# Order of a pipelined first stage: where a weight tile's scaling, a small power and a turned product stand

## The chip, the cores and the metric

The kernel runs on one core of a Trainium2 chip. The metric is device time in microseconds (us) of one launch. The core has TensorE (PE, matrix products), VectorE (DVE), ScalarE (ACT), GpSimd (POOL) and SyncE (SP, which issues DMAs). Each executes its own instruction stream in order; the streams meet through semaphores.

## The reference

A small two-layer network over 2048 rows of 512 numbers. Each of its four steps adds a gated term to x. Only the first step's stage is touched:

```python
x = x + tanh(g_xattn[0]) * L0_xattn(layernorm(x), token_ids, ctx, ctx, ctx)
#   expert e of a row = token_id // 6250, limited to 3; C = ctx[e], 512 x 512
#   g = silu(h @ C.T);  u = h @ C.T;  y = (g * u) @ C.T
x = x + tanh(g_ffn[0]) * L0_ffn(layernorm(x), w_gate, w_up, w_down)   # block-quantized MLP, width 2048
x = x + tanh(g_xattn[1]) * L1_xattn(layernorm(x), ctx, ctx, gamma)    # 8 heads
x = x + tanh(g_ffn[1]) * L1_ffn(layernorm(x), ...)                    # 64 routed experts, 6 per row, and a shared one
```

The layernorm takes the row's mean m and variance v and gives (x - m) / sqrt(v + 1e-5). Gate and up of the first expert step are the same product, since both are given ctx; it is called z below. Before the second step its weights (three 2048 x 512 matrices) are quantized: in blocks of 32, by the block's largest exponent, to a tiny float format.

## The kernel before, in words

The first stage does two things side by side. It sorts the rows by expert into SLOTS = 19 slots of 128 rows (three more than 16, as an expert's last slot may be partly filled) and computes y for each slot; and it quantizes and turns the NT = 16 weight tiles (128 x 1536: a part of gate, up and down) for the second step. The slots' loop variable is j; the tiles' is n. TILED (L319) names the slots in which a tile is handled: all but 6, 12 and 18; tile_at(j) (L315) gives the tile.

Work on a slot: GpSimd gathers its rows by an indirect DMA into hin (gather, L674). ScalarE takes the mean and variance into hmv (measure, L1837; for the first four slots VectorE does it). GpSimd's deviation (L679) adds EPS, raises to the power -0.5 and multiplies by minus the mean: three instructions on 128 x 1, L683 to L685, into hrs. ScalarE's normal_h (L1800) applies them. TensorE turns the rows (turn_h, L1427), ScalarE copies them to hT (ht, L1808), TensorE multiplies by the expert's matrix (z, L1438; four k-steps of 128 x 512 f32, each two matmul instructions) into bank 2 or 3. ScalarE computes silu (L1813), VectorE multiplies silu by z (product, L1002) into prod, TensorE turns prod (turn_a, L1447) into bank 1, ScalarE copies it (at, L1818), TensorE multiplies again (y, L1454), ScalarE scales and copies y (L1823), and GpSimd scatters it to HBM (scatter, L706). The expert of a slot is not known beforehand: expert(j) (L1434) reads it into a register of TensorE and the matmuls address the matrix by it.

Work on a tile: SP loads it (load_w, L526; a buffer of two tiles, so the load of n+3 waits until GpSimd is done with n+1). VectorE takes the largest magnitude of each block of 32 (top, L963) and makes powers of two from it (scales, L969 and L972). GpSimd multiplies the tile by the inverse (normal, L691, 128 x 1536 f32). ScalarE squares the result (square, L1829). VectorE rounds with two three-operand instructions (push, L978; pull, L984), limits (L987) and multiplies back (L990). SP turns the tile by DMA (L543, L545).

The order is written out by hand in each engine's loop over j. In slot j:

- TensorE (L1474): z(j+1), turn_a(j), turn_h(j+2), y(j).
- ScalarE (L1857): silu(j+1), at(j), ht(j+2), square(n+1), y copy(j), normal_h(j+3), measure(j+4).
- VectorE (L1015): scales(n+1), top(n+2), product(j+1), push(n), pull(n).
- GpSimd (L709): deviation(j+3), normal(n+1), scatter(j-1), gather(j+5).
- SP (L549): a load of part of x (j = 1 to 8), load_w(n+3), turn_w(n).

`own.link` makes an engine wait for the instruction just issued. `need` is a wait that is left out while its value is not positive. After the 19 slots the y rows are read back from HBM and added to x, and the second step begins.

Of the kernel before, what the change touches and what calls it, by code (L numbers as in the profile page):

```python
# [13 lines left out]
ALU = mybir.AluOpType  # L14
ACT = mybir.ActivationFunctionType
# [3 lines left out]
D = 512  # L19
# [3 lines left out]
KD = D // P  # L23
EPS = 1e-5
# [3 lines left out]
SLOTS = NT + E0 - 1  # L28
# [28 lines left out]
def need(eng, sem, value):  # L57

    if isinstance(value, int) and value <= 0:
        return  # L60
    eng.wait_ge(sem, value)
# [36 lines left out]
def build(nc, x, ids, ctx, g_xattn, g_ffn, w_gate, w_up, w_down, gamma, gate_w, bias,  # L98
# [9 lines left out]
    with ExitStack() as st:  # L108
        def sb(name, shape, dt=F32):
            return st.enter_context(nc.sbuf_tensor(name, shape, dt))  # L110

        def sem(name):
            return st.enter_context(nc.semaphore(name))
# [3 lines left out]
        def steps(eng, name):  # L117

            if name not in chains:
                chains[name] = Steps(eng, sem(f"{name}_steps"))  # L120
            chains[name].eng = eng
            return chains[name]
# [10 lines left out]
        neg_half = sb("neg_half", [P, 1])  # L133
# [14 lines left out]
        def arena(cols, dt=F32):  # L148

            a = whole[0][:, used[0]:used[0] + cols]  # L150
            used[0] += cols
            assert used[0] <= whole[0].shape[1], used[0]
            return a if dt is F32 else a.bitcast(dt)
# [8 lines left out]
        def bank(n, m=1):  # L162
            return PS[:, 512 * n:512 * (n + m)]
# [13 lines left out]
        h_stats, h_rstd, h_ready = sem("h_stats"), sem("h_rstd"), sem("h_ready")  # L177
        h_turned, ht_out, z_done, sil_ready = sem("h_turned"), sem("ht_out"), sem("z_done"), sem("sil_ready")
        a_ready, a_turned, at_out, y_done, y_out = (sem(n) for n in ("a_ready", "a_turned", "at_out", "y_done", "y_out"))
# [9 lines left out]
        HR = 5  # L189
        hin = arena(HR * D).rearrange("p (r d) -> p r d", r=HR)  # L190
# [11 lines left out]
        unread_h = arena(D // 2, BF16)  # L202
        centre_h = arena(2)
        hmv = arena(4 * 2).rearrange("p (r n) -> p r n", r=4)
        hrs = arena(4 * 2).rearrange("p (r n) -> p r n", r=4)
# [38 lines left out]
        def blocks(a, n=BLK):  # L244
            return a.rearrange("p (b n) -> p b n", n=n)

        def spread(a, n=BLK):
            return a.unsqueeze(2).to_broadcast([a.shape[0], a.shape[1], n])
# [66 lines left out]
        def tile_at(j):  # L315

            return j - j // 6
# [143 lines left out]
        both = arena(2 * E1)[0:CAP].rearrange("p (h e) -> p h e", h=2)  # L461
# [18 lines left out]
        def rest_of(a):  # L480

            return a[:, D:SW].rearrange("p (q c) -> p q c", q=2)
# [40 lines left out]
        with nc.Block() as block:  # L523
# [129 lines left out]
            def _(pool):  # L653
                own = steps(pool, "pool")
# [24 lines left out]
                def deviation(j):  # L679

                    r = j % 4
                    pool.wait_ge(h_stats, j + 1)
                    own.link(pool.tensor_scalar(hrs[:, r, 0:1], hmv[:, r, 1:2], EPS, None, ALU.add))  # L683
                    own.link(pool.tensor_tensor(hrs[:, r, 0:1], hrs[:, r, 0:1], neg_half[:, 0:1], ALU.pow))
                    pool.tensor_scalar(hrs[:, r, 1:2], hmv[:, r, 0:1], hrs[:, r, 0:1], -1.0, ALU.mult, ALU.mult).then_inc(h_rstd, 1)  # L685

                def normal(n):

                    pool.wait_ge(winv_ready, n + 1)
                    need(pool, wu_ready, n - 1)  # L690
                    pool.tensor_tensor(blocks(wy[:, n % 2, :]), blocks(wraw[:, n % 2, :]), spread(winv[:, n % 4, :]),  # L691
                                       ALU.mult).then_inc(wy_ready, 1)
# [14 lines left out]
                                            ysb[:, j % 2, :], None).then_inc(y_stored[j % 2], 16)  # L707

                for j in range(SLOTS):  # L709
                    if j + 3 < SLOTS:  # L710
                        deviation(j + 3)
                    if j == SLOTS - 1:
                        scatter(j - 1)
                    if j in TILED and tile_at(j) + 1 < NT:
                        normal(tile_at(j) + 1)
                    if 0 < j < SLOTS - 1:
                        scatter(j - 1)
                    if j + HR < SLOTS:
                        gather(j + HR)
# [96 lines left out]
                for s in range(STEPS4):  # L816
# [3 lines left out]
                    for h in range(2):  # L820
                        last = pool.tensor_tensor(prob[s % 4][:, h, :], prob[s % 4][:, h, :],  # L821
                                                  rec[:, s % 4, h:h + 1].to_broadcast([P, D]), ALU.mult)
# [578 lines left out]
            def _(pe):  # L1401
# [18 lines left out]
                for i in range(NT):  # L1420
                    last = pe.matmul(bank(3)[:, 0:3 * SLOTS], at_row[:, i, :], picks[:, i].rearrange("p n j -> p (n j)"),
                                     start=(i == 0), stop=(i == NT - 1))
# [11 lines left out]
                def expert(j):  # L1434

                    return pe.value_load(whose[0:1, j:j + 1], min_val=0, max_val=E0 - 1)

                def z(j, e):  # L1438
                    pe.wait_ge(ht_out, j + 1)
                    need(pe, a_ready, j - 1)  # L1440
                    for k in range(KD):
                        last = pe.matmul(bank(2 + j % 2), hT[:, j % 2, k * P:(k + 1) * P],  # L1442
                                         CT[:, bass.ds(e, 1), k, :].rearrange("p a s -> p (a s)"),
                                         start=(k == 0), stop=(k == KD - 1))
                    last.then_inc(z_done, 1)

                def turn_a(j):  # L1447
                    pe.wait_ge(a_ready, j + 1)
                    need(pe, at_out, j)
                    for k in range(KD):  # L1450
                        last = pe.transpose(bank(1)[:, k * P:(k + 1) * P], prod[:, j % 2, k * P:(k + 1) * P], ident[:, :])
                    last.then_inc(a_turned, 1)
# [16 lines left out]
                pe.wait_ge(ct_out, NT)  # L1469
                unread(2)  # L1470
                turn_h(0)
                z(0, expert(0))
                turn_h(1)
                for j in range(SLOTS):  # L1474
                    if j + 1 < SLOTS:
                        z(j + 1, expert(j + 1))
                    turn_a(j)
                    if j + 2 < SLOTS:
                        turn_h(j + 2)
                    y(j, expert(j))  # L1480
# [312 lines left out]
            def _(act):  # L1793
                own = steps(act, "act")
# [5 lines left out]
                def normal_h(j):  # L1800
                    r = j % 4
                    act.wait_ge(h_rstd, j + 1)
                    act.activation(hin[:, j % HR, :], hin[:, j % HR, :], ACT.Identity, scale=hrs[:, r, 0:1], bias=hrs[:, r, 1:2]).then_inc(h_ready, 1)

                def ht(j):
# [9 lines left out]
                def at(j):  # L1815
                    act.wait_ge(a_turned, j + 1)
                    need(act, y_done, j - 1)
                    act.activation(aT[:, j % 2, :], bank(1), ACT.Copy).then_inc(at_out, 1)  # L1818
# [12 lines left out]
                def mean_and_variance(row, both, unread_out, centre):  # L1831

                    own.link(act.activation(unread_out, row, ACT.Copy, scale=1.0 / D, accum_out=both[:, 0:1]))
                    own.link(act.activation(centre[:, 0:1], both[:, 0:1], ACT.Copy, scale=D ** -0.5))
                    return act.activation(unread_out, row, ACT.Square, scale=-D ** -0.5, bias=centre[:, 0:1], accum_out=both[:, 1:2])

                def measure(j):  # L1837

                    act.wait_ge(h_in[j % HR], 16 * (j // HR) + 16)
                    act.wait_ge(h_stats, j)  # L1840
                    need(act, h_rstd, j - 3)
                    mean_and_variance(hin[:, j % HR, :], hmv[:, j % 4, :], unread_h, centre_h).then_inc(h_stats, 1)

                act.wait_ge(g_in, 48)
                own.link(act.activation(tgate[:, 0:4], gates[:, :], ACT.Tanh))
# [9 lines left out]
                normal_h(2)  # L1855
                square(0)
                for j in range(SLOTS):  # L1857
                    if j + 1 < SLOTS:
                        silu(j + 1)
                    at(j)  # L1860
                    if j + 2 < SLOTS:
                        ht(j + 2)
                    if j in TILED and tile_at(j) + 1 < NT:
                        square(tile_at(j) + 1)
                    y(j)
                    if j + 3 < SLOTS:
                        normal_h(j + 3)
                    if j + 4 < SLOTS:
                        measure(j + 4)
# [180 lines left out]
                for odd in range(2):  # L2050
                    last = act.activation(rest_of(ssil_l)[odd * FR:(odd + 1) * FR], tiles_of(bank(6)[0:FR, :], odd), ACT.Silu)
                last.then_inc(ssil_ready, 1)
                for odd in range(2):
                    last = act.activation(ub_l.rearrange("p (q c) -> p q c", q=2)[odd * FR:(odd + 1) * FR],
                                          tiles_of(bank(6)[FR:2 * FR, :], odd), ACT.Copy)
# [22 lines left out]
```

## Time and profile before

| | |
|---|---|
| time, median of 3 runs | 970.74 us (970.57 to 975.65) |
| profiled execution | 973.69 us, of which span 971.9 |
| TensorE busy in the span | 892.1 us (92%) |
| VectorE | 648.9 us (67%) |
| ScalarE | 416.3 us (43%) |
| GpSimd | 602.7 us (62%) |
| granted TensorE clock, mean | 0.980 |
| first z of the stage; last y | starts at 24.83 us; starts at 187.75 us |

Busy times are sums over instructions of one profiled execution, and idle time of an engine is given with what ended it. A line of the timeline gives start, duration, engine, line of the kernel, operation and tiles; where instructions of the same kind stand together it merges them (x8). ARENA, XNT, SLAB, CT and X are large regions in SBUF which hold many tiles; PS is PSUM. Starts are of more use than durations for TensorE, whose matmuls overlap.

### The profile page before, as it was taken

The page shows a single profiled execution, that of the slowest core. Times are in us where ns is not written, and L with a number is a line of the kernel's source. Part 1 is how long each engine was busy: PE and PEld are TensorE (multiplying, and loading weights), DVE is VectorE, ACT ScalarE, POOL GpSimd, SP SyncE. Part 2 cuts the span into 40 slices and gives each one's busy share as a digit, 9 for nine tenths or more (in the row PEclk, how much of TensorE's full clock was granted, in tenths as well). Part 3 has the DMA queues.
Part 4 walks back from the last instruction along what each step waited for, and adds up shares of the span by engine and source line. Part 5 has one row for each costly group of instructions (what it writes and reads, how often), then busy time and mean ns, then how long its engine had stood idle before and what let it go on. Part 6 is the DMA issues. An engine that isn't in the chain of part 4 may idle for free. (4 is left out here: it accounts for less than half of the span.)

```text
span 971.9 us, 14970 instructions
## 1 busy us (share of the span) xinstructions
PE 892.1 (92%) x5010; PEld 421.1 (43%) x5010; DVE 648.9 (67%) x1094; ACT 416.3 (43%) x971; POOL 602.7 (62%) x550
## 2 busy tenths in 40 slices
PE   5999989968999999899999999998999999999981
PEld 4444444423444434455445545334444545454430
DVE  5797988759998997788888887981333434333322
ACT  4566666315555543666666654332121212121100
POOL 4587977448999997787767761115455555555350
PEclk9999999999999999999999999998999999999996
DMA  8499774493234434410003109878999999999878
GB/s 288 119 246 255 206 189 131 99 182 55 55 55 66 68 58 93 177 63 23 23 23 100 53 29 342 326 276 263 321 331 320 334 330 329 335 322 336 263 124 207
DMA packets 130858, 180.17 MB, mean 185 GB/s; under 512 B 75312, under 2 KB 75456, under 8 KB 130400
## 3 DMA queue, kind: packets, MB, share of 16 engines
q1 hardware_dynamic: 114112, 135.43, 45.5%
q0 software_dynamic: 16672, 43.79, 19.0%
q8 instruction: 42, 0.69, 0.3%
q14 instruction: 32, 0.26, 0.1%
HBM read 130.72 MB, written 35.48 MB: 171 GB/s over the span
## 5 line engine op out<-in xcount | busy, mean ns | idle before, releaser
L821 POOL TENSOR_TENSOR ARENA<-ARENA 128x512 f32<-128x512 f32 x128 | 130.5, 1042 | 42.9 <-DVE ARENA L1135 42.8
L1498 PE MATMUL PS<-SLAB,ARENA 128*128 128x512 bf16 x512 | 116.7, 383 | 11.3 <-DVE ARENA L1062 10.4
L1933 ACT ACTIVATE ARENA<-PS,ARENA 128x512 f32<-128x512 f32 x128 | 86.6, 684 | 38.4 <-DVE ARENA L1129 38.4
L1342 DVE TENSOR_TENSOR ARENA<-PS,ARENA 128x384 f32<-128x384 f32 x48 | 26.8, 557 | 104.9 <-ACT ARENA L2033 104.9
L1357 DVE TENSOR_SCALAR ARENA<-PS,ARENA 96x512 f32<-96x512 f32 x64 | 45.0, 742 | 62.6 <-PE PS L1758 54.0
L2033 ACT ACTIVATE ARENA<-PS 128x192 f32<-128x192 f32 x48 | 15.8, 330 | 162.8 <-PE PS L1740 162.8
L854 POOL DMA_INDIRECT ARENA<-rows,idx x64 | 59.7, 933 | 39.2 <-issue 16.9
L861 POOL DMA_INDIRECT out<-ARENA,idx x32 | 45.7, 1428 | 60.8 <-DMA out<-ARENA,idx 49.9
L1498 PEld LDWEIGHTS PS<-SLAB,ARENA 128*128 128x128 bf16 x512 | 49.6, 99 | 75.9 <-issue 19.8
L1129 DVE TENSOR_REDUCE ARENA<-PS 128x2 f32<-128x1024 f32 x64 | 75.5, 1219 | 9.7 <-PE PS L1535 9.7
L1458 PE MATMUL PS<-CT,XNT 128*128 x152 | 70.2, 605 | 12.0 <-ACT XNT L1818 12.0
L861 POOL DMA_INDIRECT odd_sum<-ARENA,idx x32 | 45.6, 1424 | 47.6 <-DMA odd_sum<-ARENA,idx 45.8
L1886 ACT ACTIVATE ARENA<-PS 128x512 f32<-128x512 f32 x64 | 38.1, 596 | 84.4 <-PE PS L1498 84.4
L1442 PE MATMUL PS<-CT,ARENA 128*128 x152 | 70.2, 606 | 1.6 <-ACT ARENA L1808 1.6
L762 POOL TENSOR_TENSOR ARENA<-ARENA 128x1024 f32<-128x1024 f32 x32 | 61.5, 1921 | 16.2 <-DVE ARENA L1071 15.6
L1740 PE MATMUL PS<-SLAB,ARENA 128*32 128x384 f32 x720 | 68.8, 501 | 1.3 <-issue 1.3
L1551 PEld LDWEIGHTS PS<-ident,ARENA 128*128 128x128 f32 x512 | 54.7, 140 | 29.1 <-POOL ARENA L821 24.2
L1551 PE MATMUL PS<-ident,ARENA 128*128 128x128 f32 x512 | 64.7, 278 | 0.9 <-POOL ARENA L821 0.7
L1519 PE MATMUL PS<-SLAB,ARENA 128*128 128x512 bf16 x256 | 59.6, 384 | 6.1 <-DMA ARENA<-ARENA 4.1
L1535 PE MATMUL PS<-ARENA 64*128 64x512 f32 x256 | 64.6, 619 | 0.5 <-ACT ARENA L1933 0.3
L1564 PE MATMUL PS<-XNT,CT 128*64 128x512 f32 x256 | 61.8, 604 | 0.8 <-ACT XNT L1942 0.8
L769 POOL TENSOR_TENSOR ARENA<-ARENA 128x1024 bf16<-128x1024 fp8e4 x32 | 60.5, 1910 | 2.7 <-DVE ARENA L1076 2.7
(278 smaller groups left out, 1752.1 us busy)
## 6 DMA issues: line engine op xcount, KB each, us to landing
SLAB<-in_L_ffn_w_gate SPq DMA_DIRECT2D x30, 384.0 KB
SLAB<-in_L_ffn_w_up SPq DMA_DIRECT2D x30, 384.0 KB
X<-in_L_ffn_w_down SPq DMA_DIRECT2D x14, 768.0 KB, 21.5
SLAB<-in_L_ffn_w_down SPq DMA_DIRECT2D x10, 768.0 KB, 20.6
CT<-in_L_ffn_w_gate SPq DMA_DIRECT2D x16, 384.0 KB, 16.1
CT<-in_L_ffn_w_up SPq DMA_DIRECT2D x16, 384.0 KB, 17.8
X<-in_ctx SPq DMA_DIRECT2D x4, 1024.0 KB, 8.9
XNT<-in_L_ffn_w_gate SPq DMA_DIRECT2D x16, 256.0 KB, 2.8
```

What stands on the lines that cost most here:

```text
L762: pool.tensor_tensor(blocks(iy[:, h, :]), blocks(inter[:, par, h, :]), spread(iinv[:, h, :]), ALU.mult).then_inc(iy_ready, 1)
L821: last = pool.tensor_tensor(prob[s % 4][:, h, :], prob[s % 4][:, h, :], rec[:, s % 4, h:h + 1].to_broadcast([P, D]), ALU.mult)
L861: pool.indirect_dma_start((out, odd_sum)[e % 2], bass.IndirectOffsetOnAxis(ap=idx[0:CAP, e:e + 1], axis=0), ob[e % OR][0:CAP, :], None, co ...
L1129: dve.tensor_reduce(nmax[:, s % 4, :], bank(2 * (s % 2), 2).rearrange("p (h d) -> p h d", h=2), AX.X, ALU.max, negate=True).then_inc(max_r ...
L1442: last = pe.matmul(bank(2 + j % 2), hT[:, j % 2, k * P:(k + 1) * P], CT[:, bass.ds(e, 1), k, :].rearrange("p a s -> p (a s)"), start=(k == ...
L1458: last = pe.matmul(bank(4 + j % 2), aT[:, j % 2, k * P:(k + 1) * P], CT[:, bass.ds(e, 1), k, :].rearrange("p a s -> p (a s)"), start=(k == ...
L1498: last = pe.matmul(bank(b), QT[:, par, k * P:(k + 1) * P], w[:, k, c * D:(c + 1) * D], start=(k == 0), stop=(k == KD - 1))
L1535: last = pe.matmul(bank(2 * (s % 2) + h), qn[rows_h, i % 2, c * P:(c + 1) * P], keys4[rows_h, i % 4, :], start=True, stop=True)
L1551: last = pe.transpose(bank(turned_bank(s, h))[:, k * P:(k + 1) * P], prob[s % 4][:, h, k * P:(k + 1) * P], ident[:, :])
L1564: last = pe.matmul(bank(VBANK)[h * DH:h * DH + DH, :], CT[:, b, k, r * P + h * DH:r * P + h * DH + DH], PT[h][i % 2][:, k, :], start=(k == ...
L1740: last = pe.matmul(bank(2 + j % 2)[QW * b:QW * (b + 1), 0:2 * F1].rearrange("p (n f) -> p n f", n=2), bT[:, k, P * j + QW * b:P * j + QW * ...
L1933: last = act.activation(prob[s % 4][:, h, :], bank(2 * (s % 2) + h), ACT.Exp, bias=nmax[:, s % 4, h:h + 1], accum_out=esum[:, s % 4, h:h + 1])
```

## The change

GpSimd does normal(n+1) ahead of deviation(j+3), except in slot 0. For slots 4 and later, deviation is one instruction, the power. EPS is added by ScalarE at the end of measure, which now also stores minus the mean (the sign of the scale is turned); ScalarE makes the product of minus the mean and the power ahead of normal_h. TensorE's z(j+1) is split: two k-steps, then turn_a(j), then the other two; the expert's register is read for each half. ScalarE does at(j) ahead of silu(j+1).

```diff
 def deviation(j):
     r = j % 4
     pool.wait_ge(h_stats, j + 1)
+    if j >= 4:
+        pool.wait_ge(h_ready, j - 3)
+        pool.tensor_tensor(hrs[:, r, 0:1], hmv[:, r, 1:2], neg_half[:, 0:1], ALU.pow).then_inc(h_rstd, 1)
+        return
...
 for j in range(SLOTS):                                   # GpSimd
-    if j + 3 < SLOTS:
-        deviation(j + 3)
+    if j == 0:
+        deviation(3)
     if j == SLOTS - 1:
         scatter(j - 1)
     if j in TILED and tile_at(j) + 1 < NT:
         normal(tile_at(j) + 1)
+    if 0 < j and j + 3 < SLOTS:
+        deviation(j + 3)
     if 0 < j < SLOTS - 1:
         scatter(j - 1)
...
-def z(j, e):
-    pe.wait_ge(ht_out, j + 1)
-    need(pe, a_ready, j - 1)
-    for k in range(KD):
+def z(j, e, part):
+    if part[0] == 0:
+        pe.wait_ge(ht_out, j + 1)
+        need(pe, a_ready, j - 1)
+    for k in part:
         last = pe.matmul(bank(2 + j % 2), hT[:, j % 2, k * P:(k + 1) * P], ...)
-    last.then_inc(z_done, 1)
+    if part[-1] == KD - 1:
+        last.then_inc(z_done, 1)
...
 for j in range(SLOTS):                                   # TensorE
     if j + 1 < SLOTS:
-        z(j + 1, expert(j + 1))
+        z(j + 1, expert(j + 1), range(KD // 2))
     turn_a(j)
+    if j + 1 < SLOTS:
+        z(j + 1, expert(j + 1), range(KD // 2, KD))
     if j + 2 < SLOTS:
         turn_h(j + 2)
     y(j, expert(j))
...
 def normal_h(j):                                         # ScalarE
     r = j % 4
     act.wait_ge(h_rstd, j + 1)
+    if j >= 4:
+        own.link(act.activation(hrs[:, r, 1:2], hmv[:, r, 0:1], ACT.Copy, scale=hrs[:, r, 0:1]))
     act.activation(hin[:, j % HR, :], hin[:, j % HR, :], ACT.Identity, scale=..., bias=...)
...
 def measure(j):
     ...
-    mean_and_variance(hin[:, j % HR, :], hmv[:, j % 4, :], unread_h, centre_h).then_inc(h_stats, 1)
+    both = hmv[:, j % 4, :]
+    own.link(act.activation(unread_h, hin[:, j % HR, :], ACT.Copy, scale=-1.0 / D, accum_out=both[:, 0:1]))
+    own.link(act.activation(centre_h[:, 0:1], both[:, 0:1], ACT.Copy, scale=D ** -0.5))
+    own.link(act.activation(unread_h, hin[:, j % HR, :], ACT.Square, scale=D ** -0.5, bias=centre_h[:, 0:1],
+                   accum_out=both[:, 1:2]))
+    act.activation(both[:, 1:2], both[:, 1:2], ACT.Copy, bias=EPS).then_inc(h_stats, 1)
...
 for j in range(SLOTS):
+    at(j)
     if j + 1 < SLOTS:
         silu(j + 1)
-    at(j)
     if j + 2 < SLOTS:
         ht(j + 2)
```

## Rows read from the trace of the kernel before

**Rows 1.** Waits, 20 to 200 us: who waited for whom: us, times, longest.

```profile
ACT ARENA L1829 <- POOL XNT L691: 38.1, 14, 3.0
PE PS L1458 <- ACT XNT L1818: 12.0, 19, 0.9
DVE ARENA L963 <- DMA XNT<-in_L_ffn_w_down: 5.8, 4, 3.8
```

**Rows 2.** Timeline of slots 2 and 3: start, duration, engine, line, operation.

```profile
52.47 0.19 DVE L972 TENSOR_SCALAR ARENA<-ARENA 128x48 int16<-128x48 int16 x1
53.47 2.76 POOL L691 TENSOR_TENSOR XNT<-XNT,ARENA 128x1536 f32<-128x1536 f32 x1
54.83 3.01 DVE L978 SCALAR_TENSOR_TENSOR ARENA<-ARENA,XNT 128x1536 f32<-128x1536 bf16 x1
56.26 1.48 ACT L1829 ACTIVATE ARENA<-XNT 128x1536 bf16<-128x1536 f32 x1 [2.68 <-POOL XNT L691]
56.40 2.42 POOL L706 DMA_INDIRECT gain<-ARENA  x1 [0.17 <-issue]
56.76 3.60 PE L1442 MATMUL PS<-CT,ARENA 128*128 x8
57.65 0.67 ACT L1823 ACTIVATE ARENA<-PS,tgate 128x512 f32<-128x512 f32 x1
57.88 1.76 DVE L984 SCALAR_TENSOR_TENSOR ARENA<-ARENA 128x1536 bf16<-128x1536 bf16 x1
59.12 1.37 POOL L676 DMA_INDIRECT ARENA<-in_x,ARENA  x1 [0.30 <-issue]
59.66 0.21 ACT L1834 ACTIVATE ARENA<-ARENA 128x1 f32<-128x1 f32 x1
59.67 0.56 DVE L987 TENSOR_SCALAR ARENA<-ARENA 128x1536 bf16<-128x1536 bf16 x1
59.90 0.72 ACT L1835 ACTIVATE ARENA<-ARENA 128x512 bf16<-128x512 f32 x1
60.19 0.60 PE L1451 MATMUL PS<-ident,XNT 128*128 128x128 f32 x4
60.26 0.96 DVE L990 TENSOR_TENSOR ARENA<-ARENA 128x1536 bf16<-128x1536 bf16 x1
60.62 0.58 ACT L1813 ACTIVATE ARENA<-PS 128x512 f32<-128x512 f32 x1
60.63 0.60 PE L1431 MATMUL PS<-ident,ARENA 128*128 128x128 f32 x4
60.80 0.57 POOL L683 TENSOR_SCALAR ARENA<-ARENA 128x1 f32<-128x1 f32 x1 [0.31 <-ACT ARENA L1835]
61.10 0.58 ACT L1818 ACTIVATE XNT<-PS 128x512 f32<-128x512 f32 x1
61.38 0.19 DVE L972 TENSOR_SCALAR ARENA<-ARENA 128x48 int16<-128x48 int16 x1
61.46 0.57 POOL L684 TENSOR_TENSOR ARENA<-ARENA,neg_half 128x1 f32<-128x1 f32 x1
62.36 2.76 POOL L691 TENSOR_TENSOR XNT<-XNT,ARENA 128x1536 f32<-128x1536 f32 x1
```

**Rows 3.** Timeline: starts of y(0), y(3) and y(18), and the copy of y(18).

```profile
36.45 3.70 PE L1458 MATMUL PS<-CT,XNT 128*128 x8 [0.39 <-ACT XNT L1818]
...
61.82 3.70 PE L1458 MATMUL PS<-CT,XNT 128*128 x8 [0.59 <-ACT XNT L1818]
...
187.75 3.69 PE L1458 MATMUL PS<-CT,XNT 128*128 x8 [0.91 <-ACT XNT L1818]
...
191.49 0.69 ACT L1823 ACTIVATE ARENA<-PS,tgate 128x512 f32<-128x512 f32 x1 [3.87 <-PE PS L1458]
```

**Rows 4.** Timeline: a push beside no normal, and a scatter beside no push.

```profile
73.93 1.75 DVE L978 SCALAR_TENSOR_TENSOR ARENA<-ARENA,XNT 128x1536 f32<-128x1536 bf16 x1
...
89.23 1.10 POOL L706 DMA_INDIRECT gain<-ARENA  x1 [0.17 <-issue]
```

More of the change, by code:

```diff
@@ L1471, in _ @@
                 turn_h(0)
-                z(0, expert(0))
+                z(0, expert(0), range(KD))
                 turn_h(1)
```

## The prediction

> **What bounds the kernel now.** I read the table of waits of the first stage first, then the timeline slot by slot, then the two ends of the stage. The change touches only the stage of 19 slots, roughly 25 to 192 us. From that stage's last store on, everything is started by waits on it, so whatever the stage gains should reach the end unshortened.
>
> TensorE waits 12.0 us there, in 19 waits of at most 0.9 us, all ahead of y(j) (L1458) and all for ScalarE's copy of the turned product, at(j) at L1818 [rows 1]. The issue chain of a slot is z at 56.76, turn_a at 60.19 (3.43 later), turn_h at 60.63 (0.44 later) [rows 2], then y at 61.82, after 0.59 idle [rows 3]. Without an idle time a slot would be 3.43 + 0.44 + 0.44 + 3.43 = 7.74 us. The real ones: y(0) starts at 36.45 and y(18) at 187.75 [rows 3], 151.3 us for 18 steps, 8.4 on average, of which the last is a short one (5.04; no z and no turn_h in it).
>
> A slot such as the one in the timeline lasts 8.89 us, and what closes that is not TensorE but a loop over ScalarE and GpSimd [rows 2]: GpSimd's normal (53.47) to ScalarE's square (56.26) 2.79; to the y copy (57.65) 1.39; to L1834 (59.66) 2.01; to L1835 (59.90) 0.24; to GpSimd's deviation (60.80) 0.90; its three small instructions to the next normal (62.36) 1.56. Sum 8.89. ScalarE waits 38.1 us in 14 squares for normal [rows 1]: that is this loop, and the copy at(j) is late because ScalarE runs late in it.
>
> **The locked port.** VectorE's push (L978, two inputs from SBUF) takes 1.75 alone [rows 4], but 3.01 from 54.83 on, because normal ran until 56.23; it ended 1.61 after that [rows 2]. GpSimd in turn is held by VectorE: the scatter takes 1.10 alone [rows 4], but from 56.40 it ends at 58.82, 0.98 after push's end at 57.84; the gather ends 0.85 after L984's end; L683 (0.57) ends 0.15 after L990's end [rows 2]. So GpSimd is let in at the end of one VectorE instruction. The Trainium skill, page "GPSIMD Engine Reference", section "8. Key points", says that GpSimd shares its SBUF interfaces with VectorE and contends with VectorE instructions that have two SBUF inputs or run in a two-port mode; by that rule the moved pow cannot be free, which speaks against this change; the trace agrees (1.61 and 0.15 above). Without such contention the sum would be the first rival below.
>
> **The change part by part.**
> 1. z(j+1) in halves around turn_a(j). The transposes move 1.72 us (half of 3.43) forward, so at(j) can run under the second half of z and turn_h: 1.72 + 0.44 = 2.16 us of cover for an at copy that needs 0.72 to y's start (61.10 to 61.82) [rows 2, 3]. 18 of 19 gaps can go; that of j = 18 (0.91, no z behind it [rows 3]) stays. So at most 12.0 - 0.9 = 11.1 us from this part alone, and z's pause adds no matmul. It adds a second read of the expert's register on TensorE's queue, between the four transposes and z's second half. No row shows this read. Ahead of y it fits between turn_h's start and y, 1.19 us [rows 2, 3], 0.44 of it under transposes, so its price is 0 (or a few hundredths of loss or gain) to 0.75 per slot. I take 0, since ahead of z, where it also stands, there is no idle row, and as a ScalarE loop of 8.0 (below) leaves 0.26 of room in a slot.
> 2. at before silu on ScalarE. Nothing is added. at is queued ahead and no longer waits for z's end; silu(j+1) comes 0.5 later at worst, and what waits for it is VectorE's product, whose user turn_a is over half a slot away. Taken at nothing; if VectorE were late by more than about 3 us, it would cost.
> 3. GpSimd: for j >= 4 the three instructions (1.56) become one pow, 0.57 alone (L684) [rows 2], and it stands behind normal. Normal no longer waits for ScalarE's measure: the 8.89 loop is cut.
> 4. ScalarE takes over two small Copies per slot, each linked or dependent. The one ahead of normal_h costs what L1834 costs, 0.24. The variance's needs the accumulator: GpSimd was released by it 0.90 after L1835's start, the next ScalarE instruction started 0.72 after it [rows 2]. I take the Copy done and the next started at 1.05, so 0.33. Bounds for both together: 0.3 (hidden issue) to 0.9. The two sign and scale edits in measure cost nothing.
>
> **The new loop on ScalarE.** y(j) to its copy 3.74 (187.75 to 191.49) [rows 3]; copy to L1834 2.01 + 0.24; L1834 to L1835 0.24; to at 1.05; at to the next y 0.72. Sum 8.00. TensorE alone needs 7.74, so in an undisturbed slot ScalarE closes it and TensorE still idles some 0.26. Where no measure is left (j >= 15) 7.8.
>
> **The new loop of GpSimd and VectorE.** Time N is the start of normal. VectorE: L972 starts 0.29 before N (its 0.19 and a handoff of 0.1, an estimate). In the old slot push starts 2.36 after L972 (52.47 to 54.83), so it now starts at N+2.07 and is held until normal ends at N+2.76. Push ends at N+4.37 (1.61), L984 at N+6.17, L987 starts at N+6.20, L990 at N+6.79 and ends at N+7.75; next L972 1.12 after L990's start, N+7.91, next normal possible at N+8.20. GpSimd: pow, queued at N+2.9, is let in at push's end and done at N+4.6; scatter, started at N+4.7, gets in at L984's end and is done at N+7.15; gather starts 0.3 later, gets in at L990's end, is done at N+8.6; next normal N+8.8. So where normal and push overlap, the slot is 8.8, hardly under 8.89. Where VectorE is ahead (behind slots 0, 6 and 12, in which it has no tile or starts early), normal is over before push starts, and there is slack: square may start as late as 6.7 after z's start (y copy at 3.43+0.44+0.44+3.74 = 8.05, less square's 1.39), so normal at 3.9. Each slot of 8.8 against 8.0 uses 0.8 of it. From a start near 1 to 2 that is three to four slots; I take three full 8.8 slots in the first six, two in the second, none in the third (it ends first): 5 in all. Bounds: 0 and 12.
>
> Behind normal queue pow, scatter and gather. pow gates normal_h(j+3): N+4.6, where ScalarE comes to it at about N+2.79+1.39+0.6 = N+4.8 (square, then the y copy, whose length in the row is 0.67). That is hidden by 0.2 only; past it, each 0.1 is one of TensorE's. Scatter and gather have a slot of room. SP's loads of the next weight tile start at normal's end as before; VectorE waited 5.8 us for them in 4 waits, 3.8 of it at the very start [rows 1], so 2.0 in the stage. With shorter slots this may double; I take 0.5 of it as reaching TensorE, bounds 0 and 3.
>
> **Sum.** y(0) comes 0.65 earlier (its gap and the move of turn_a(0)): 35.8. Then 1 x 7.8 (first step), 9 x 8.0, 5 x 8.8, 1 x 7.8 (15 to 16), 7.4 (16 to 17, no turn_h: 3.43 + 0.44 + 3.53), 5.04: 144.0. y(18) starts at 179.8 + 0.5 = 180.3 instead of 187.75: 7.5 us less. The profiled execution took 973.69 us (span 971.9), 2.95 above the median of 970.74; the difference carried over to the median gives 963.2.
>
> **The rivals.**
> - The lock doesn't close the loop: no 8.8 slots, all 14 at 8.0. 5 x 0.8 + 0.5 more: gain 12, 958.7. For it: VectorE gets well ahead in slots 0, 6 and 12. Against it: its own loop is 8.2 at least where normal and push overlap.
> - The lock closes nearly all tiled slots: 12 x 8.8 + 2 x 8.0, that is 7 x 0.8 = 5.6 more, gain 2: 968.8. The register read at 0.5 and late weights lead to the same place. For it: the pow's wait is certain. Against: GpSimd has slack in the free slots.
> - Slower: the pow is let in only behind both push and L984. Then it is done at N+6.6, 1.8 after ScalarE wants it; scatter follows at N+7.8, the gather ends at N+9.1 (L990's end, a start 0.3 later, 1.0 of its own), and normal starts at N+9.4. The slot is 9.4; at 12 of them 12 x 9.4 + 2 x 8.0 = 128.8 instead of 116: 12.8 more, 5 us slower than before: 976. It decides from a slot of 8.9 on, i.e. if the pow ends later than N+5.3. Against it: scatter and gather were let in at the first end of a VectorE instruction.
> - The copies on ScalarE alone cost 0.9 and TensorE waits as before: loop 8.3, gain 5: 966. It lies in the forecast's range.
>
> **How the numbers follow.** Forecast (gain 4.9 to 9.5, own range 961 to 966) 0.52; no lock 0.17; lock everywhere 0.17; slower 0.08; something else 0.06, half of it near no change. A measurement of this kernel tells 0.5%, 4.9 us, from no change. Faster: 0.52 + 0.17 + 0.05 + 0.03 = 0.77; same 0.15; slower 0.08. The range takes in the no-lock case and most of lock everywhere: 957.5 to 969.5.
>
> **What would show it.** Right: TensorE's waits ahead of L1458 fall from 12.0 to under 5 us; undisturbed slots of 8.0 with at directly behind the last measure instruction; the pow lasting about 1.7 behind a normal that overlaps push; y(18) near 180. Wrong: slots above 8.9 with normal_h waiting for the pow, or idle times between turn_a and z's second half, or the start of y(18) moved but the end of the kernel not moved with it.

## The result

The changed kernel took 967.19 us (median of 9 runs, 964.08 to 969.62), the kernel before 973.41 (9 runs, 969.98 to 975.65). The ratio is 0.995, 95% interval 0.9931 to 0.997. Run again (e11 below), it was 0.9957 (0.9931 to 0.9984). So the change gains 4.9 us, between 2.9 and 6.7 (the two medians alone differ by 6.2); forecast was 7.5. The profiled execution took 968.57 us (span 966.8).

The stage did much of what was forecast. The waits of its engines, 20 to 200 us (who waited for whom: us, times, longest). The lines of the changed kernel: L1466 is y, L1449 z, L1459 turn_a, L1437 turn_h, L1830 at, L1841 square, L1835 the y copy, L1814 and L1815 normal_h, L1855 to L1859 measure, L695 normal, L685 the pow, L710 scatter, L969 top, L975 and L978 scales, L1011 product, L984 push, L990 pull:

```profile
ACT ARENA L1841 <- POOL XNT L695: 16.9, 12, 3.5
DVE ARENA L969 <- DMA XNT<-in_L_ffn_w_down: 10.0, 8, 3.4
PE PS L1466 <- ACT XNT L1830: 6.8, 8, 1.8
```

Against [rows 1]: ScalarE's wait for normal fell from 38.1 to 16.9 us, TensorE's for at from 12.0 to 6.8, in 8 waits instead of 19. That is above the 5 us that the prediction named as a sign of being right. And VectorE's wait for weights rose from 5.8 to 10.0.

An undisturbed slot, in the timeline (start, duration, engine, line; in all timelines shown, some rows are left out):

```profile
102.72 3.69 PE L1466 MATMUL PS<-CT,XNT 128*128 x8
...
106.25 1.88 PE L1449 MATMUL PS<-CT,ARENA 128*128 x4
106.45 0.69 ACT L1835 ACTIVATE ARENA<-PS,tgate 128x512 f32<-128x512 f32 x1 [0.92 <-PE PS L1466]
107.03 0.28 ACT L1814 ACTIVATE ARENA<-ARENA 128x1 f32<-128x1 f32 x1
107.35 0.81 ACT L1815 ACTIVATE ARENA<-ARENA 128x512 f32<-128x512 f32 x1
...
107.96 0.60 PE L1459 MATMUL PS<-ident,XNT 128*128 128x128 f32 x4
...
108.07 0.61 ACT L1855 ACTIVATE ARENA<-ARENA 128x512 bf16<-128x512 f32 x1
...
108.40 1.88 PE L1449 MATMUL PS<-CT,ARENA 128*128 x4
...
109.05 0.72 ACT L1857 ACTIVATE ARENA<-ARENA 128x512 bf16<-128x512 f32 x1
...
109.89 0.20 ACT L1859 ACTIVATE ARENA<-ARENA 128x1 f32<-128x1 f32 x1
110.00 0.58 ACT L1830 ACTIVATE XNT<-PS 128x512 f32<-128x512 f32 x1
110.12 0.60 PE L1437 MATMUL PS<-ident,ARENA 128*128 128x128 f32 x4
...
110.72 1.12 PE L1466 MATMUL PS<-CT,XNT 128*128 x2
```

y to y is 110.72 - 102.72 = 8.00 us. at stands directly behind the last instruction of measure (L1859), and y starts 0.72 behind at: the loop is ScalarE's. turn_a (107.96) lies 1.71 after z's start, and z's second half follows it by 0.44 like any transposes: the second read of the expert's register cost nothing.

The 18 steps from y(0) to y(18) (times of slots, from the starts of L1466 and, before, L1458):

| kernel | steps 0-1 to 17-18 | sum |
|---|---|---|
| before | 8.39 8.39 8.59 8.89 8.89 8.94 8.39 8.39 8.57 8.89 8.89 8.89 8.39 8.39 8.57 8.39 8.39 5.05 | 151.3 |
| changed | 7.74 8.18 8.01 8.38 10.11 8.65 9.74 8.01 8.00 8.01 8.56 8.46 8.00 8.01 8.01 7.84 7.31 4.95 | 146.0 |

These steps repeat: two more profiles of the changed kernel gave 145.6 and 145.3, a second one of before 151.5. So the steps gave 5.3 us (forecast 151.3 - 144.5 = 6.8). y(0) starts 2.56 earlier (36.45 to 33.89), but only 0.55 of that is the change's. In that profile of before z(0) ran partly at the lower clock (granted 0.72 from 24 to 30 us, in the changed one 1.00), its 8 matmuls taking 5.39 instead of 3.70, and it began 0.31 later. From z(0)'s start to y(0) it is 11.62 before and 11.06 in e11 below, the changed kernel at that lower clock; at the full clock it is 9.92 in e4 below, whose first slots are those of before, and 9.37 in the changed kernel. So the stage is 5.3 + 0.55 = 5.9 us shorter in this pair. Over all profiles of the two kernels the steps take 151.4 and 145.6 on average, and the stage is 5.8 + 0.55 = 6.3 us shorter.

y(18) starts at 179.86, where 180.3 was forecast. That it is so near is luck: the full clock at z(0) gave 1.7 us, and the steps took 1.5 more than forecast. In e11, at the lower clock, y(18) starts at 181.42.

The two long steps are 4 to 5 (10.11) and 6 to 7 (9.74). In the first, the weights were late:

```profile
57.03 0.19 DVE L978 TENSOR_SCALAR ARENA<-ARENA 128x48 int16<-128x48 int16 x1
...
59.92 1.75 DVE L969 TENSOR_REDUCE ARENA<-XNT 128x48 f32<-128x1536 f32 x1 [2.70 <-DMA XNT<-in_L_ffn_w_down]
...
67.75 2.75 POOL L695 TENSOR_TENSOR XNT<-XNT,ARENA 128x1536 f32<-128x1536 f32 x1 [2.95 <-DVE ARENA L978]
...
70.53 1.49 ACT L1841 ACTIVATE ARENA<-XNT 128x1536 bf16<-128x1536 f32 x1 [3.50 <-POOL XNT L695]
...
76.31 3.70 PE L1466 MATMUL PS<-CT,XNT 128*128 x8 [1.84 <-ACT XNT L1830]
```

VectorE waits 2.70 for w_down, so its next scales come late, GpSimd waits for them (2.95), ScalarE for GpSimd (3.50), and TensorE idles 1.84 ahead of y(5). In the second, ScalarE's measure waited for a gathered slot:

```profile
92.05 0.63 ACT L1855 ACTIVATE ARENA<-ARENA 128x512 bf16<-128x512 f32 x1 [1.63 <-DMA ARENA<-in_x,ARENA]
...
94.71 2.84 PE L1466 MATMUL PS<-CT,XNT 128*128 x6 [1.74 <-ACT XNT L1830]
```

The transfers took longer in the stretch from 45 to 95 us (issues, KB each, median us to landing), first in the kernel before, then in the changed one:

```profile
XNT<-in_L_ffn_w_down SPq DMA_DIRECT2D x5, 256.0 KB, 4.6
SLAB<-ARENA SPq DMA_TRANSPOSE x10, 3.4
ARENA<-in_x,ARENA POOLq DMA_INDIRECT x6, 4.8
```

```profile
XNT<-in_L_ffn_w_down SPq DMA_DIRECT2D x5, 256.0 KB, 6.6
SLAB<-ARENA SPq DMA_TRANSPOSE x10, 5.9
ARENA<-in_x,ARENA POOLq DMA_INDIRECT x6, 6.7
```

The busy share of the 16 DMA engines in the six stretches of 8 us from 45 on was 0.65, 0.93, 0.97, 0.96, 0.92, 0.99 before, and 0.98, 1.05, 1.02, 0.78, 1.15, 1.09 after. More data per microsecond is not what did it: from 45 to 95 us the two kernels moved 12.26 and 12.33 MB. The same bytes took longer, and e3 and e6 below bear on why.

The locked port made slots of 8.4 to 8.7 us, not 8.8:

```profile
75.80 1.74 DVE L969 TENSOR_REDUCE ARENA<-XNT 128x48 f32<-128x1536 f32 x1
...
76.41 2.78 POOL L695 TENSOR_TENSOR XNT<-XNT,ARENA 128x1536 f32<-128x1536 f32 x1
...
77.47 0.68 DVE L1011 TENSOR_TENSOR XNT<-ARENA,PS 128x512 f32<-128x512 f32 x1
78.06 2.75 DVE L984 SCALAR_TENSOR_TENSOR ARENA<-ARENA,XNT 128x1536 f32<-128x1536 bf16 x1
...
79.13 2.11 POOL L685 TENSOR_TENSOR ARENA<-ARENA,neg_half 128x1 f32<-128x1 f32 x1
...
81.43 2.10 POOL L710 DMA_INDIRECT gain<-ARENA  x1 [0.19 <-ACT ARENA L1835]
```

Push (L984), begun under normal, takes 2.75 and ends at 80.81. The pow (L685), 0.57 alone [rows 2], takes 2.11 and ends at 81.24, 0.43 after push; the scatter then takes 2.10 instead of 1.10 [rows 4] and ends at 83.53, 0.93 after the pull (L990). Ten of the 15 pows of this profile take 2.07 to 2.13, also in slots of 8.00: a slot gets longer only where its slack is used up. The product (L1011, its second input from PSUM) and top (one input) are not stretched under normal. The Trainium skill, page "GPSIMD Engine Reference", section "8. Key points", names two SBUF inputs and the two-port modes as the cases of contention; by that rule the trace agrees, 1.74 and 0.68 as elsewhere against 2.75 for 1.75.

### The profile page after: what moved, and what is told of

Read it like the earlier page. It is cut to its first block, busy times and chain, and to the rows that moved or that the text cites. A ratio compares the mean times of both kernels' runs of the same rounds, so it can differ in the third digit from the quotient of the medians.

```text
span 966.8 us, 15023 instructions
## 1 busy us (share of the span) xinstructions
PE 887.5 (92%) x4994; PEld 418.8 (43%) x5010; DVE 636.4 (66%) x1094; ACT 425.5 (44%) x1001; POOL 599.7 (62%) x520
## 4 chain that ended last, share of the span: by engine, by line
PE 48%; POOL 15%; issue 7%; DVE 6%; DMA 3%; ACT 1%; POOLq 0%; DVEq 0%; ACTq 0%
PE PS L1750 12%; PE PS L1768 8%; PE PS L1574 6%; PE PS L1545 6%; PE PS L1561 6%; POOL ARENA L775 4%; POOL ARENA L768 4%; PE PS L1718 3%; PE PS L386 2%; DMA SLAB<-odd_sum 2%; PE PS L1730 2%; DVE ARENA L1329 1%; PE PS L1508 1%; DVE ARENA L1328 1%; POOL ARENA L763 1%
## 5 line engine op out<-in xcount | busy, mean ns | idle before, releaser
L1950 ACT ACTIVATE ARENA<-PS,ARENA 128x512 f32<-128x512 f32 x128 | 86.7, 685 | 38.1 <-DVE ARENA L1135 38.1
L1135 DVE TENSOR_REDUCE ARENA<-PS 128x2 f32<-128x1024 f32 x64 | 75.5, 1219 | 8.1 <-PE PS L1545 8.1
L1466 PE MATMUL PS<-CT,XNT 128*128 x152 | 69.8, 602 | 6.8 <-ACT XNT L1830 6.8
L1449 PE MATMUL PS<-CT,ARENA 128*128 x152 | 71.5, 594 | 1.6 <-ACT ARENA L1820 1.6
```

The costliest lines, as they stand in the source:

```text
L1135: dve.tensor_reduce(nmax[:, s % 4, :], bank(2 * (s % 2), 2).rearrange("p (h d) -> p h d", h=2), AX.X, ALU.max, negate=True).then_inc(max_r ...
L1950: last = act.activation(prob[s % 4][:, h, :], bank(2 * (s % 2) + h), ACT.Exp, bias=nmax[:, s % 4, h:h + 1], accum_out=esum[:, s % 4, h:h + 1])
```

## The experiments

"Steps" is y(0) to y(18); "tiles" is the second step's first 15 tile steps, from VectorE's first product of tile 0 to that of tile 15 (L1068 in the changed kernel, L1062 before), which e7 and later name.

**e1: TensorE's part alone.** The kernel before with z split and at ahead of silu:

```diff
-                        z(j + 1, expert(j + 1))
+                        z(j + 1, expert(j + 1), range(KD // 2))
                     turn_a(j)
+                    if j + 1 < SLOTS:
+                        z(j + 1, expert(j + 1), range(KD // 2, KD))
...
+                    at(j)
                     if j + 1 < SLOTS:
                         silu(j + 1)
-                    at(j)
```

> The kernel before with TensorE's and ScalarE's part of the change alone: z split around turn_a, at ahead of silu; GpSimd and measure as before. Theory (each engine loop closes its own slots): TensorE's waits ahead of y fall in slots behind 0, 6 and 12, which go from 8.4 to 7.8, but the loop normal, square, y copy, normal_h, measure, deviation (8.89) then closes nearly all other tiled slots: y(18) 2 to 4 us earlier than before (184 to 186), time 0.2 to 0.4% under before. Rival (the waits of TensorE were the bound): 11 us earlier, 177.

Ratio 0.9982 (0.996 to 1.0004). Steps 148.0, y(18) at 183.7. Nine steps are 8.89 or 8.90, the others 7.3 to 8.2 (the last 4.95): the loop over normal, square, measure and deviation takes over, as the theory says. GpSimd's normals of that loop, start and duration:

```profile
61.52 2.76 POOL L691 TENSOR_TENSOR XNT<-XNT,ARENA 128x1536 f32<-128x1536 f32 x1
...
70.42 2.77 POOL L691 TENSOR_TENSOR XNT<-XNT,ARENA 128x1536 f32<-128x1536 f32 x1
```

**e2: GpSimd's and measure's part alone.** The changed kernel with TensorE's and ScalarE's order of before:

```diff
-                        z(j + 1, expert(j + 1), range(KD // 2))
+                        z(j + 1, expert(j + 1), range(KD))
                     turn_a(j)
-                    if j + 1 < SLOTS:
-                        z(j + 1, expert(j + 1), range(KD // 2, KD))
...
-                    at(j)
                     if j + 1 < SLOTS:
                         silu(j + 1)
+                    at(j)
```

> The change with TensorE's and ScalarE's order of before: z whole, silu ahead of at; GpSimd's and measure's part stays. Theory: no slot is closed by the 8.89 loop, but ScalarE's loop is now 8.0 plus 0.5 for silu ahead of at: undisturbed slots 8.4 to 8.5 and TensorE's waits about as before (9 to 12 us); y(18) 1 to 3 us earlier than before, time 0.1 to 0.3% under. Rival (GpSimd's order is what brought the whole gain): 5 us earlier.

Ratio 0.9995 (0.9976 to 1.0014). Steps 149.4, y(18) at 183.9. Thirteen steps of 8.49 on end, no 8.89 and no 8.00; TensorE waits 10.0 us for at, in 19 waits. y(18) comes 3.8 earlier, over the 1 to 3 expected; z(0) ran at the full clock in this profile. Its 8.49 is the 8.00 loop plus silu ahead of at (101.45 to 101.93):

```profile
101.35 0.20 ACT L1857 ACTIVATE ARENA<-ARENA 128x1 f32<-128x1 f32 x1
101.45 0.58 ACT L1823 ACTIVATE ARENA<-PS 128x512 f32<-128x512 f32 x1
...
101.93 0.59 ACT L1828 ACTIVATE XNT<-PS 128x512 f32<-128x512 f32 x1
...
102.66 3.70 PE L1466 MATMUL PS<-CT,XNT 128*128 x8 [0.49 <-ACT XNT L1828]
```

In steps the parts give 3.3 (e1) and 1.9 us (e2), in sum 5.2, and the whole change 5.3: in this stage they add. In time neither part is told from no change, as both intervals hold 1.

**e3, e4: the x loads later.** The changed kernel (e3) and the one before (e4) with one edit:

```diff
-                    if 1 <= j <= NT // 2:
+                    for m in {12: (0, 1), 13: (2,), 14: (3,), 15: (4, 5), 16: (6, 7)}.get(j, ()):
                         need(sp, c_turned, NT)
-                        sp.dma_start(X[:, 2 * j - 2:2 * j, :], x_v[:, 2 * j - 2:2 * j, :]).then_inc(x_in, 16)
+                        sp.dma_start(X[:, 2 * m:2 * m + 2, :], x_v[:, 2 * m:2 * m + 2, :]).then_inc(x_in, 16)
```

> The changed kernel with SP's eight loads of x (512 KB each) moved from slots 1 to 8 to slots 12 to 16 (2, 1, 1, 2, 2), where few weights are loaded. Theory (in slots 4 and 6 of the changed kernel, 10.1 and 9.7 us long, the DMA queues were full, and late weights and a late gather closed them): no slot above 8.8, landing of w_down back under 5 us, VectorE's waits for weights from 10.0 to about 4, y(18) 3 to 4 us earlier than in the changed kernel (176 to 177), time 0.3 to 0.4% under it. Rival (GpSimd's and VectorE's port closes these slots and the DMAs are only seen beside it): slots 4 and 6 at 8.7, gain under 1.5 us.

> The kernel before with the same move of the x loads and nothing else. Theory: before, the 8.89 loop over ScalarE and GpSimd closed these slots, so free DMA queues give little: y(18) within 0.5 us of before, time within 0.2%. Rival (DMA was already the bound before): slots 3 to 6 fall under 8.6, 2 us or more.

e3: ratio 0.9907 (0.9882 to 0.9931). Steps 144.1; step 4 to 5 fell from 10.11 to 8.57, step 6 to 7 only to 9.15, where measure still waits 1.03 for its gather; VectorE still waits 7.9 us for weights, 5.3 of them in one wait ahead of the slots. So the x loads have a part in the 10.1, but half of what was expected came: the busy share stays at 0.95 to 1.08 from 53 to 93 us, and the gathers land no sooner (6.6). Three more profiles of e3's kernel (e10, e12, and e9 up to y(18)) have steps of 143.5, 143.0 and 144.1. e4: ratio 0.9984 (0.9967 to 1.0002), steps 151.2 against 151.3: before, the transfers bounded nothing.

**e5: no EPS.** e3's kernel, less the Copy:

```diff
-                    own.link(act.activation(unread_h, hin[:, j % HR, :], ACT.Square, scale=D ** -0.5, bias=centre_h[:, 0:1],
-                                   accum_out=both[:, 1:2]))
-                    act.activation(both[:, 1:2], both[:, 1:2], ACT.Copy, bias=EPS).then_inc(h_stats, 1)
+                    act.activation(unread_h, hin[:, j % HR, :], ACT.Square, scale=D ** -0.5, bias=centre_h[:, 0:1],
+                                   accum_out=both[:, 1:2]).then_inc(h_stats, 1)
```

> e3's kernel without the Copy that adds EPS to the variance at the end of measure (EPS is left out for slots 4 and later). Theory: ScalarE's loop of 8.00 closes the undisturbed slots, and this Copy is 0.2 to 0.33 of it, so they fall to 7.75 to 7.8, where TensorE's own 7.74 takes over; slots closed by the locked port stay at 8.65; y(0) to y(18) 1.5 to 2.5 us shorter than e3's 144.1, time about 0.2% under e3. Rival (8.00 is a loop without ScalarE's small copies): undisturbed slots stay at 8.0.

Steps 142.2, 2.0 under e3. Undisturbed slots are 7.77 and TensorE has no idle time in them:

```profile
157.97 3.62 PE L1466 MATMUL PS<-CT,XNT 128*128 x8
161.43 1.88 PE L1449 MATMUL PS<-CT,ARENA 128*128 x4
163.15 0.60 PE L1459 MATMUL PS<-ident,XNT 128*128 128x128 f32 x4
163.58 1.88 PE L1449 MATMUL PS<-CT,ARENA 128*128 x4
165.30 0.60 PE L1437 MATMUL PS<-ident,ARENA 128*128 128x128 f32 x4
165.74 2.74 PE L1466 MATMUL PS<-CT,XNT 128*128 x6
```

So the small Copies on ScalarE are what holds the slot at 8.00. The time decides nothing: ratio 0.9907 (0.9879 to 0.9936), as e3's, where e10 and e12, which run e3's kernel again, gave 0.9941 and 0.9944.

**e6: no pow.** e3's kernel with the power left out, the factor of normal_h being the variance itself. GpSimd's waits for measure and for normal_h go with it; ScalarE waits for its own instructions instead:

```diff
                 def deviation(j):
...
                     if j >= 4:
-                        pool.wait_ge(h_ready, j - 3)
-                        pool.tensor_tensor(hrs[:, r, 0:1], hmv[:, r, 1:2], neg_half[:, 0:1], ALU.pow).then_inc(h_rstd, 1)
                         return
...
-                    act.wait_ge(h_rstd, j + 1)
-                    if j >= 4:
-                        own.link(act.activation(hrs[:, r, 1:2], hmv[:, r, 0:1], ACT.Copy, scale=hrs[:, r, 0:1]))
+                    if j < 4:
+                        act.wait_ge(h_rstd, j + 1)
+                    else:
+                        act.wait_ge(h_stats, j + 1)
+                        own.link(act.activation(hrs[:, r, 1:2], hmv[:, r, 0:1], ACT.Copy, scale=hmv[:, r, 1:2]))
...
```

> e3's kernel without GpSimd's power for slots 4 and later: the variance itself is taken as the factor (the power is left out), GpSimd does normal, scatter and gather. Theory: the slots of 8.65 are GpSimd's queue, in which pow, scatter and gather are each let in at the end of a VectorE instruction; without the pow the scatter is let in at push's end and the gather at L984's, so GpSimd is done before VectorE's own loop (8.2), and these slots fall to 8.2 or less; undisturbed slots stay at 8.0. Rival (VectorE alone closes them): 8.6 stays.

Steps 139.9, 4.2 under e3, and every step from 2 to 15 is 8.00 to 8.06. TensorE's waits ahead of y (here L1464) are down to the one of y(18):

```profile
PE PS L1464 <- ACT XNT L1830: 0.9, 1, 0.9
```

In e3's long slots the pow had not waited for ScalarE. This one starts as normal ends (74.86 + 2.78 = 77.64) and takes 2.11:

```profile
74.86 2.78 POOL L695 TENSOR_TENSOR XNT<-XNT,ARENA 128x1536 f32<-128x1536 f32 x1
77.58 2.11 POOL L685 TENSOR_TENSOR ARENA<-ARENA,neg_half 128x1 f32<-128x1 f32 x1
```

So it is the pow's own time behind push, not the waits that went with it, that makes the slots of 8.4 to 8.7. From normal to normal it is 8.65 in e3 (66.21 to 74.86; put at 8.8) and 8.19 in e6 (64.73 to 72.92), there closed by VectorE's own loop (GpSimd waits 1.17 for the scales), which was put at 8.20 and which the slack hides. The 9.15 is gone too; the same kernel as e3 has 9.18 and 8.41 there in e10 and e12, so this one is less certain.

e6 also says what fills the DMA queues. With the same x loads as e3 and shorter slots it moves more from 45 to 95 us (10.19 MB, e3 9.87), yet the busy share of the six stretches is 0.80, 0.83, 0.79, 0.74, 0.91, 0.89 (e3: 0.78, 0.95, 1.06, 1.04, 0.96, 1.08), VectorE waits 0.9 us for weights between 50 and 170 us, and the gathers land sooner. First e3, then e6:

```profile
ARENA<-in_x,ARENA POOLq DMA_INDIRECT x7, 6.6
```

```profile
ARENA<-in_x,ARENA POOLq DMA_INDIRECT x7, 4.6
```

So short slots alone do not make the transfers late; when GpSimd gets to send its scatter and gather, and what they then meet, counts for more. No run has the x loads in their old place and no pow, so the two causes of the 10.1 are not parted. e6 ran once: 964.28 us.

**e7, e8: both kernels again.**

> The changed kernel once more, unchanged, for a second profile. Theory A (the second step's tiles are slower there by how the half-clock stretches and the transposes fall in this kernel): its 15 tile steps again take 170 us or more against 166 before. Theory B (that differs from run to run): anything from 166 to 172. The stage's steps y(0) to y(18) 146.0 again within 0.5.

> The kernel before once more, unchanged, for a second profile. y(0) to y(18) 151.3 again within 0.3; y(0) at 34.9 or 36.5, as the first z is at full or half clock. The second step's 15 tile steps 166 under theory A, 166 to 172 under theory B.

e7: steps 145.6, tiles 165.7, y(18) at 179.5, span 963.3. e8: steps 151.5, tiles 165.6, y(18) at 187.8, span 974.5. The changed kernel's first profile had the same stage and tiles of 170.4, span 966.8: what differs between its two profiles is the second step. So 170 is not fixed to this kernel, as theory A had it.

**e9, e10: TensorE kept busy ahead of the second step.** e9 is e3's kernel with

```diff
-                unread(12)
+                unread(15)
```

> e3's kernel with 15 instead of 12 unread products behind y(18), which fill 2.6 of the 3.4 us in which TensorE idles ahead of the second step's first tile. Theory (the half-clock stretches at 194.1, 204.4 and 218.0 us of e3's profile, 13.6 us in all, follow that idle time and lengthen the first tiles and, by their phase, the DMA transposes' later ones): fewer stretches between 190 and 225, tile steps 1 and 2 at 10.7 and 11.2 instead of 12.3 and 12.3, 15 steps 165 to 166.5 instead of 172.7, time 2 to 5 us under the same kernel with 12. Rival (the stretches come whatever stands there): no difference of over 1 us.

> e3's kernel once more, on the same chip as e9, to compare with. 0.9% under before as in e3 (0.9907), y(0) to y(18) 144 within 0.5; the second step's 15 tile steps somewhere from 166 to 173 if they differ from run to run.

e9 0.9952 (0.9932 to 0.9972), e10 0.9941 (0.991 to 0.9972); tiles 173.5 and 172.3. The theory fell: e9 is no faster than e10. In its one profile the granted clock of 190 to 204 us did rise, from 0.76 (e10) to 1.00 (e9), but that of 204 to 230 fell from 0.87 to 0.74, and the first two tile steps took 13.5 and 13.6 (12.3 and 12.3 in e10). The rows of e10, then of e9 (stretch, its length, busy us of PE, PEld, DVE, ACT and POOL with counts, granted clock, DMA share, GB/s):

```profile
190.00:204.00 14.00, 9.33 (x27) 3.49 (x26) 8.19 (x19) 2.45 (x4) 5.59 (x13) 0.76 1.10 197
204.00:230.00 26.00, 20.36 (x78) 8.46 (x80) 19.99 (x34) 11.07 (x26) 18.65 (x16) 0.87 0.41 73
```

```profile
190.00:204.00 14.00, 10.08 (x34) 4.19 (x33) 8.52 (x19) 1.94 (x4) 5.59 (x13) 1.00 1.07 193
204.00:230.00 26.00, 19.75 (x64) 7.78 (x66) 17.49 (x31) 10.35 (x24) 16.19 (x15) 0.74 0.48 78
```

The other profiles of e3's kernel (e3, e12) have 0.76 in the first stretch as e10 has. So in e9's profile the low clock stands later; with one profile of it, that the three products moved it is likely, not shown.

**e11, e12: the changed kernel and e3's on one chip.**

> The changed kernel, unchanged, timed on one chip beside e12. Its ratio to before 0.995 again within 0.002; y(0) to y(18) 146.0 within 0.5. Open from e3, e9 and e10: whether the 15 tile steps of the second step (170.4 and 165.7 us in two profiles of this kernel, 165.6 and 165.9 in those of before) give part of the gain back: if so, 170 or more here in about every second profile.

> e3's kernel, beside the changed one on the same chip. Stage theory: its stage is 1.9 us shorter (144.1 against 146.0), so 0.2% under e11. Rival (the second step gives it back, 172 us in three profiles): the same time as e11 within 0.1%.

e11 0.9957 (0.9931 to 0.9984), steps 145.3, tiles 169.9; e12 0.9944 (0.9921 to 0.9968), steps 143.0, tiles 170.0. The medians are 968.49 and 967.24. The x loads' move is 0.1% here, which decides neither for the 0.2% nor for the rival; by the ratios of e3, e10 and e12 it lies between that and 0.4%, and isn't told apart from the changed kernel. It beats the kernel before in all three.

## Why the prediction was off

By its own steps:

1. **What bounds the stage: right.** e1 shows the 8.89 loop closing nine steps once TensorE's gaps are gone, and e2 that it is gone with the GpSimd part.
2. **The split of z and the register read: right.** The read cost nothing that shows: 0.44 from turn_a to z's second half, as without it. All waits ahead of y but that of y(18) went in e6; in the changed kernel 6.8 us stayed, which points 4 and 5 account for.
3. **ScalarE's loop of 8.00: right to 0.01.** Its two Copies cost 0.32 and 0.23 (0.24 and 0.33 taken). e5 shows that they, not the transposes, close the slot.
4. **The port: the mechanism right, its size too large.** 8.4 to 8.7 instead of 8.8, though the pow took 2.1 and not the 1.7 it was put at; changed, the middle 14 steps hold 2.0 us over 8.0 in four such slots (8.38, 8.65, 8.56, 8.46), where 4.0 in five was taken. e6 shows that the pow makes them. Four slots are neither none nor nearly all, so the rivals with no lock and with a lock everywhere are out. The slower rival (the pow let in only behind L984) is out: the pow ended 0.43 after push in the rows above.
5. **Late transfers: the term mis-sized, beyond its bound, and priced by the wrong rule.** "I take 0.5 of it as reaching TensorE, bounds 0 and 3": the two steps of 10.11 and 9.74 hold 3.9 over 8.0 (3.5 and 3.1 in e7 and e11). What was priced was the wait of before, doubled for shorter slots. The gathers, said to have "a slot of room", were not priced at all, and one of them closed the 9.74. The runs show that the lateness hangs on what the transfers meet: with the x loads moved, the first of the two steps loses 1.5 (e3), and without the pow as well both are at 8.0 in still shorter slots (e6). Points 4 and 5 together make the steps 1.5 longer than forecast.
6. **"Whatever the stage gains should reach the end unshortened": wrong.** In the first pair of profiles y(18) is 7.9 earlier, and so is VectorE's first product of the second step (213.6 to 205.7), but the last scores of the third step (L1129, L1135) only 4.4 (571.1 to 566.7) and the end 5.1. The loss lies in the second step's tiles. They take 165.9 and 165.6 in the two profiles of before, 166.3, 166.1 and 166.3 in e4, e1 and e2; in the changed kernel 170.4, 165.7 and 169.9, in e3 and its kin (e10, e12, e9) 172.7, 172.3, 170.0, 173.5, in e6 170.8, in e5 167.4. All five profiles of kernels that lack a part of the change are at 166; of the nine with TensorE's and GpSimd's part both, seven are over 169. TensorE's waits for the turned halves, 205 to 400 us, are in the changed kernel and then in its fast second profile:

```profile
PE PS L1529 <- DMA ARENA<-ARENA: 7.6, 7, 1.3
```

```profile
PE PS L1529 <- DMA ARENA<-ARENA: 3.9, 5, 1.2
```

That costs the change on average some 168.7 - 166 = 2.7 us in three profiles, and puts the stage's 6.3 at about 3.6, within the measured 2.9 to 6.7. It is an account from few profiles: behind the third step's last scores the rest of the kernel takes 396.3 to 403.4 us over all of them, in no order by kernel. Why the second step falls into the slower pattern stays open: a longer second tile step (12.3 instead of 11.2) stood ahead of it in e3, e6, e10, e12 and the first profile, but also in e2, e4 and e5, which stayed fast or nearly so, and not in e11 (170).

There was a smaller fault in the base: the forecast's 963.2 was taken off a median of three runs, 970.74; nine gave 973.41. The interval in the ratio is the better measure of the gain.

## What to carry to other kernels

When a loop over engines is cut, price the next one on each engine, instruction by instruction: here that gave 8.00 for 8.00. Do it for the transfers as well. Before, the DMA engines were busy for 0.92 to 0.99 of the time from 53 to 93 us, with no wait that mattered, and the new order of GpSimd's work turned hidden transfers into the bound of two slots; the size of that could not be had by scaling the old wait with the slot. A load that nothing waits for (here x) is a candidate to be moved to where the queues are free: it gave 1.9 us of the stage, and between 0.1 and 0.4% of the time, not clear of noise. A small GpSimd instruction put between a long GpSimd one and its scatter is not small while VectorE has a two-input instruction waiting: here 0.57 us became 2.1. And follow a gain to the end of the kernel before counting it: here some 2.7 us of it were lost in the next step.

## What the runs showed of the hardware

A pow on 128 x 1 took 0.57 us alone and, in the changed kernel's first profile, 2.07 to 2.13 behind a push that had waited for GpSimd's normal; an indirect scatter took 1.05 and 2.10, a gather 0.97 and up to 2.22. The push, let in first, took 1.75 alone and up to 2.75. The profiled executions began z(0) at a full or a partly lower clock (granted 1.00 or 0.72 from 24 to 30 us; its 8 matmuls 3.70 or 5.39 us), the same kernel at either from run to run, which alone moves the start of y(0) by 1.7 us. The busy share of the DMA engines is no measure of bytes: 9.87 MB went with shares of up to 1.08 in e3, 10.19 MB with up to 0.91 in e6. Three more products on TensorE ahead of a stage went with a stretch of lower clock standing later (0.76 to 1.00, then 0.87 to 0.74), without a gain.
